# A mixture's router rewritten, its low weights kept in DRAM and loaded back by ScalarE's queue

## The chip, the cores and the metric

The kernel runs on one core of one Trainium2 chip (trn2). The metric is the device time of one launch in microseconds (us): three runs of the kernel before gave 1119.69, 1119.74 and 1122.4 us, a median of 1119.74 us. All times below are microseconds unless they are marked ns.

## What is computed

The input x has 4096 rows of 256 numbers (2 sequences of 2048). The reference, cut to what matters:

```python
x = x + attn_a(layernorm(x))   # banded attention over 64 rows, then a layer norm of its own
x = x + ffn(layernorm(x))      # mixture of 8 experts, 2 chosen per row
x = x + attn_b(layernorm(x))   # linear attention, 16 heads
x = x + ffn(layernorm(x))      # the same mixture again, with the same weights

def ffn(x):                    # E=8 experts, D=256, H=512
    logits = x @ Wg + bg
    probs = softmax(logits / 5.0)
    vals, idx = top_k(probs, 2)
    gates = vals placed at idx, divided by (their sum + 1e-9)
    h = gelu(x @ W1[e] + b1[e]);  out = h @ W2[e] + b2[e]
    return sum over e of gates[e] * out[e]
```

## The kernel before

The program is a chain of blocks. In a block each engine runs its own list of instructions, semaphores order them, and a block ends for all engines together. The blocks are: attention, then a mixture (three blocks: rows, slots, experts), then linear attention, then the second mixture (the same three).

**Split weights.** A matrix product in fp32 is made from three products of rounded parts: a number is rounded to the `F32R` type (high part), and what is left of it is the low part. `w1_hi` and `w2_hi` hold the rounded expert weights for the whole program. They are made in attention: SP loads one expert's 512 KB at a time into `stage` (L232, two halves p = 0, 1 for W1 and W2), and ScalarE rounds it (`round_weights`, L357). The low parts `w1_lo` and `w2_lo` take too much room to live through linear attention. So each mixture loads all weights once more and GpSimd subtracts (`left_by_rounding`, L630): W1 in the rows block, W2 in the slots block.

**Attention.** Eight groups g of four tiles of 128 rows. TensorE projects group g, turns the normalised rows of group g+1 (`turn`, L221) and attends for group g-1. VectorE computes means and inverse deviations (`moments`, L171 to L187, 18 tiny dependent instructions), writes the normalised rows (L214, `a_rows_sb`), normalises the attention's result (`out_rows`, L411, `n_sb`), and masks scores (L426 to L433). GpSimd's loop does, for group g, `residual(g-2)` (L510, L515: weight and add to x) and `biases(g)` (L502, L505). SP stores the finished x from there (L318).

**Rows block.** SP loads a group of x (L656), VectorE normalises it (L214), SP stores it to the table in DRAM (L660), TensorE turns it and multiplies by `wg` (L221, L743), ScalarE copies. There are two buffers for x and two for the rows, and SP's list holds for each group a store, the load of the group after the next, and a load of weights (L232).

**Slots block (the router).** VectorE works almost alone: bias, softmax, the first and second maximum of each row, gates, counts per expert from two TensorE products (L950, L951), the position of each pair (row, expert) in a sorted list of slots, and two one-hot matrices (L925, L927) in four quarters of 16 pairs. GpSimd and ScalarE multiply the smaller one by tile number and by partition number (L839, L851), and 64 TensorE products (L957) add them up into the list of rows of each slot (`idx`). Meanwhile SP loads W2, GpSimd subtracts, and at the end SP loads the biases `b1_sb`, `b2_sb` (L826, L827) and stores the gates (L829).

**Experts block.** 71 tiles of 128 slots: gather rows by `idx` (L1011), two products with gelu between, scatter-add (L1018). The change does not touch it.

The order of work comes from the order of the statements in each engine's function: no scheduler moves anything, and a DMA queue starts its transfers in the order of issue.

## Time and profile before

| | us |
|---|---|
| median of 3 runs | 1119.74 |
| the profiled execution's own time | 1120.97 |
| its span (first to last instruction) | 1119.2 |
| TensorE busy | 875.4 (78%) |
| VectorE busy | 668.5 (60%) |
| GpSimd busy | 580.1 (52%) |
| ScalarE busy | 429.5 (38%) |

The shares are averages over blocks with quite different limits. The blocks follow one another, so a block that grows or shrinks by some time moves the end by that time. Engines are named PE (TensorE), DVE (VectorE), ACT (ScalarE), POOL (GpSimd) and SP; PEclk is TensorE's granted clock as a share of 2.4 GHz. L630 is line 630 of the kernel before.

### The profile page before, as it was taken

Reading aid. Unit: us, or ns where it says so; the run is one execution under the profiler, and the core shown is the slowest. Engines: PE = TensorE matmul, PEld = TensorE weight load, DVE = VectorE, ACT = ScalarE, POOL = GpSimd, SP = SyncE. Lnnn points to the kernel's source line nnn. Section 1 sums busy time; section 2 is a strip of 40 time slices with the busy share of each in tenths; the row PEclk is TensorE's granted clock in tenths of the full one; section 3 lists DMA queues with packets and bytes.
Section 4 is the critical chain, followed back from the end, with each engine's and each line's share of the span. In section 5 each row is a group of like instructions: output and inputs, shape, how many; then the busy total and the mean of one; then the engine's idle time right before and its main releaser. Section 6 shows DMA issues by size and latency. Waiting matters only on the chain. (4 is left out here: it accounts for less than half of the span.)

```text
span 1119.2 us, 22048 instructions
## 1 busy us (share of the span) xinstructions
PE 875.4 (78%) x5428; PEld 750.0 (67%) x5429; DVE 668.5 (60%) x1656; ACT 429.5 (38%) x849; POOL 580.1 (52%) x369
## 2 busy tenths in 40 slices
PE   4999953702899999999469997957027999999996
PEld 3899952202788988888347776933026888888985
DVE  5567654398455555555277856852994555555553
ACT  2555411301445545554223332313013454554553
POOL 0265544376476777876321110024663767777764
PEclk9999986955899999999769997989557999999998
DMA  8221537761244444444340000268622444444443
GB/s 264 76 76 41 193 124 238 260 221 18 54 78 77 67 76 71 74 75 71 62 159 20 0 1 19 75 223 284 193 74 45 78 68 76 71 76 72 76 71 48
DMA packets 95297, 110.44 MB, mean 99 GB/s; under 512 B 15568, under 2 KB 83664, under 8 KB 94736
## 3 DMA queue, kind: packets, MB, share of 16 engines
q0 software_dynamic: 27264, 37.82, 20.5%
q1 hardware_dynamic: 65328, 70.19, 19.2%
q10 hardware_dynamic: 2656, 1.85, 0.7%
q8 instruction: 21, 0.34, 0.1%
q14 instruction: 28, 0.23, 0.1%
HBM read 71.01 MB, written 38.83 MB: 98 GB/s over the span
## 5 line engine op out<-in xcount | busy, mean ns | idle before, releaser
L1117 DVE TENSOR_TENSOR m_ht_lo<-m_ht,m_ht_hi 128x512 fp32r<-128x512 f32 x142 | 98.5, 693 | 151.6 <-ACT m_ht L1068 151.6
L1011 POOL DMA_INDIRECT m_xg<-row_table,m_idx x142 | 149.5, 1053 | 51.9 <-issue 46.8
L1067 ACT ACTIVATE m_ht_hi<-bank 128x512 fp32r<-128x512 f32 x142 | 85.1, 599 | 218.2 <-PE bank L1168 218.2
L630 POOL TENSOR_TENSOR m_w_lo<-m_stage,w_hi 128x1024 f32 x32 | 76.7, 2406 | 154.5 <-DMA m_stage<-in_w 154.4
L1018 POOL DMA_INDIRECT out_x<-m_y_sc,m_idx x71 | 112.7, 1588 | 61.8 <-ACT m_y_sc L1075 37.3
L1018 POOL DMA_INDIRECT sum<-m_y_sc,m_idx x71 | 112.7, 1587 | 59.5 <-ACT m_y_sc L1075 34.6
L1103 DVE TENSOR_TENSOR m_h<-bank,m_b 128x512 f32<-128x512 f32 x142 | 97.3, 685 | 25.0 <-issue 18.4
L238 PE MATMUL bank<-w_hi,m_xt_hi 128*128 x284 | 102.4, 442 | 6.8 <-issue 5.4
L238 PE MATMUL bank<-w_hi,m_ht_hi 128*128 x568 | 102.6, 303 | 2.0 <-ACT m_ht_hi L1067 1.5
L1111 DVE TENSOR_TENSOR m_y<-bank,m_b 128x256 f32<-128x256 f32 x142 | 60.2, 424 | 55.2 <-PE bank L243 54.7
L243 PE MATMUL bank<-w_hi,m_ht_lo 128*128 x568 | 91.5, 283 | 0.0
L240 PE MATMUL bank<-m_w_lo,m_ht_hi 128*128 x568 | 91.1, 282 | 0.0
L1168 PE MATMUL bank<-cst,m_h 128*128 128x128 f32 x568 | 86.9, 276 | 4.8 <-DVE m_h L1103 4.3
L243 PE MATMUL bank<-w_hi,m_xt_lo 128*128 x284 | 89.8, 398 | 0.0
L240 PE MATMUL bank<-m_w_lo,m_xt_hi 128*128 x284 | 89.7, 397 | 0.0
L1068 ACT ACTIVATE m_ht<-bank 128x512 f32<-128x512 f32 x142 | 84.2, 593 | 0.0
L238 PEld LDWEIGHTS bank<-w_hi,m_ht_hi 128*128 128x128 f32 x568 | 76.9, 189 | 3.1 <-issue 2.8
L243 PEld LDWEIGHTS bank<-w_hi,m_ht_lo 128*128 128x128 f32 x568 | 78.1, 191 | 0.3
L240 PEld LDWEIGHTS bank<-m_w_lo,m_ht_hi 128*128 128x128 f32 x568 | 77.9, 190 | 0.0
L1054 ACT ACTIVATE m_xt_hi<-bank 128x256 fp32r<-128x256 f32 x142 | 54.6, 385 | 60.3 <-PE bank L1131 44.6
L1075 ACT ACTIVATE m_y_sc<-m_y,m_xg 128x256 f32<-128x256 f32 x142 | 72.4, 510 | 3.8 <-DVE m_y L1111 3.8
L1168 PEld LDWEIGHTS bank<-cst,m_h 128*128 128x128 f32 x568 | 64.7, 141 | 9.8 <-DVE m_h L1103 8.3
(195 smaller groups left out, 1757.4 us busy)
## 6 DMA issues: line engine op xcount, KB each, us to landing
m_stage<-in_w SPq DMA_DIRECT2D x32, 512.0 KB, 4.6
a_stage<-in_w SPq DMA_DIRECT2D x16, 512.0 KB, 4.2
row_table<-m_rows_sb SPq DMA_DIRECT2D x16, 512.0 KB, 5.5
a_x_sb<-in_x SPq DMA_DIRECT2D x8, 512.0 KB, 7.2
sum<-a_x_sb SPq DMA_DIRECT2D x8, 512.0 KB, 7.0
m_x_in<-sum SPq DMA_DIRECT2D x8, 512.0 KB, 6.3
m_b<-in_b SPq DMA_DIRECT2D x2, 2048.0 KB, 8.3
b_x_sb<-sum SPq DMA_DIRECT2D x8, 512.0 KB, 3.8
```

Of the source, the lines that this page charges most:

```text
L238: pe.matmul(to, hi(k), w_hi(k), start=(k == 0), stop=False)
L240: pe.matmul(to, hi(k), w_lo(k), start=False, stop=False)
L243: mm = pe.matmul(to, lo(k), w_hi(k), start=False, stop=(k == chunks - 1))
L630: eng.tensor_tensor(of_expert(w_lo, 2 * i + p), stage[:, p, :], of_expert(w_hi, 2 * i + p).bitcast(F32), ALU.subtract).then_inc(s_lo, 1)
L1011: pool.indirect_dma_start(xg[s % RING][:, :], None, table, bass.IndirectOffsetOnAxis(idx[:, s:s + 1], 0)).then_inc(s_g[s % RING], 16)
L1018: pool.indirect_dma_start(total, bass.IndirectOffsetOnAxis(idx[:, s:s + 1], 0), y_sc[s % RING][:, :], None, compute_op=ALU.add).then_inc(s ...
L1067: act.activation(ht_hi[:, :, :], in_bank, ACT.Gelu).then_inc(f_ghi, 1)
L1068: act.activation(ht[:, :, :], in_bank, ACT.Gelu).then_inc(f_gelu, 1)
L1075: act.activation(y_sc[q][:, :], y_sb[:, :], ACT.Copy, scale=xg[q][:, ds(e + D, 1)]).then_inc(f_ys, 1)
L1103: dve.tensor_tensor(h_sb[:, :], bank[1][:, :], b1_sb[:, ds(now, 1), :].rearrange("p a n -> p (a n)"), ALU.add).then_inc(f_hb, 1)
L1117: dve.tensor_tensor(ht_lo[:, :, :], ht[:, :, :], ht_hi[:, :, :].bitcast(F32), ALU.subtract).then_inc(f_glo, 1)
L1168: mm = pe.transpose(bank[2][:, k * P:(k + 1) * P], h_sb[:, k * P:(k + 1) * P], ident)
```

## The change

1. **Low weights.** GpSimd subtracts once for both mixtures, in attention: `left_of_weights(g)` follows `biases(g)` in its loop and overwrites `stage` with the low parts. SP stores them to two new tensors in DRAM (`low`, 4.2 MB each) and only then loads the next expert into that half of `stage`. SP's stores of x are put between these.
2. **Loads of the mixture.** The rows block has no staging of W1, the slots block none of W2. Instead ScalarE issues, ahead of its first copy in the rows block, four DMAs of 2.1 MB of low weights and the two of biases (2.1 MB and 1.05 MB), all on its own queue.
3. **Router.** The gate bias is added by ScalarE in its copy of the logits (`bg_col`). Ranks, counts and positions are computed in fewer instructions. The one-hot matrices have bf16 inputs, with the 16 pairs of a quarter innermost; VectorE does the multiplication by tile number that GpSimd did; TensorE then reads both operands at a step of 16 elements. Four constants are narrowed to bf16 by GpSimd in the rows block. GpSimd does nothing in the slots block.

The diff, cut to its core:

```diff
@@ attention, SP
-                with sp.Fori(1, EXPERTS) as e:
-                    for p, w in ((0, w1), (1, w2)):
-                        sp.wait_ge(s_hi, 2 * e + p - 1)
-                        stage_weights(sp, stage, p, w, e, s_stage[p])
...
+                for e in range(EXPERTS):
+                    for p in range(2):
+                        sp.wait_ge(s_left, 2 * e + p + 1)
+                        sp.dma_start(low[p][e, :, :], stage[:, p, :]).then_inc(s_low[p], 16)
+                    if e >= 2:
+                        x_out(e - 2)
+                    if e < EXPERTS - 1:
+                        for p, w in ((0, w1), (1, w2)):
+                            sp.wait_ge(s_low[p], 16 * e + 16)
+                            stage_weights(sp, stage, p, w, e + 1, s_stage[p])
@@ attention, POOL
+                def left_of_weights(e):
+                    for q, hi in ((0, w1_hi), (1, w2_hi)):
+                        pool.wait_ge(s_hi, 2 * e + q + 1)
+                        pool.tensor_tensor(stage[:, q, :].bitcast(F32R), stage[:, q, :], of_expert(hi, e).bitcast(F32),
+                                           ALU.subtract).then_inc(s_left, 1)
...
                 with pool.Fori(2, GROUPS) as g:
                     residual(g - 2)
                     biases(g)
+                    left_of_weights(g)
@@ rows block, SP
-                for p in range(2):
-                    stage_weights(sp, stage, p, w1, p, s_stage[p])
                 with sp.Fori(0, GROUPS // 2 - 1) as i:
                     for p in range(2):
                         store(2 * i + p, p)
                         load(2 * i + p + 2, p)
-
-                        sp.wait_ge(s_lo, 2 * i + p + 1)
-                        stage_weights(sp, stage, p, w1, 2 * i + p + 2, s_stage[p])
@@ rows block, POOL
-                left_by_rounding(pool, stage, w1_lo, w1_hi, s_stage, s_lo)
+                pool.tensor_copy(cb[:, 0:P], const("before")).then_inc(s_cst, 1)
+                pool.tensor_copy(cb[:, P:2 * P], const("ones")).then_inc(s_cst, 1)
+                pool.tensor_copy(tiles_b[:, :], const("tile")).then_inc(s_cst, 1)
+                pool.tensor_copy(places[:, :, :], const("iota").unsqueeze(2).to_broadcast([P, P, PART])).then_inc(s_cst, 1)
@@ rows block, ACT
+                for i, w_lo in ((0, w1_lo), (1, w2_lo)):
+                    for h in range(2):
+                        load_low(act, i, w_lo, h * EXPERTS // 2, EXPERTS // 2, s_low[i])
+                act.dma_start(b1_sb[:, :, :], b1.partition_broadcast(P)).then_inc(s_bias, 16)
+                act.dma_start(b2_sb[:, :, :], b2.partition_broadcast(P)).then_inc(s_bias, 16)
                 copy_rows(0, 0)
@@ slots block, DVE (the choice of experts; the rest of its chain is shortened in the same way)
-                    steps.chain(dve.tensor_tensor(tmp[:, :, :], prob[:, :, :], wide(col[:, 3 + k, :]), ALU.is_equal))
-                    steps.chain(dve.tensor_tensor(tmp[:, :, :], tmp[:, :, :], by_expert(const("rank_e")), ALU.mult))
+                steps.chain(dve.scalar_tensor_tensor(tmp[:, :, :], logit[:, :, :], 0.0, rank_e, ALU.is_equal, ALU.mult))
...
-                    dve.tensor_tensor(in_slot_tile[:, p, :, :], iota[:, 0:NS1].unsqueeze(1).to_broadcast([P, PART, NS1]),
-                                      slot[:, 1, a].unsqueeze(2).to_broadcast([P, PART, NS1]), ALU.is_equal).then_inc(s_base, 1)
+                    dve.tensor_tensor(in_tile[:, p, :, :], places[:, 0:NS1, :], slot_tile[:, a].unsqueeze(1).to_broadcast([P, NS1, PART]),
+                                      ALU.is_equal).then_inc(s_tile, 1)
+                    dve.tensor_tensor(in_place[:, p, :, :], places[:, :, :], slot_place[:, a].unsqueeze(1).to_broadcast([P, P, PART]),
+                                      ALU.is_equal).then_inc(s_place, 1)
+                    dve.wait_ge(s_tile, q + 1)
+                    dve.tensor_tensor(of_pair[:, p, 0, :, :], in_tile[:, p, :, :], tiles_b[:, a].unsqueeze(1).to_broadcast([P, NS1, PART]),
+                                      ALU.mult).then_inc(s_vt, 1)
@@ slots block, PE
-                        mm = pe.matmul(bank[3][:, 0:2 * NS1], in_tile[:, q % 2, a, :], of_tile[:, q % 2, a, :, :],
+                        mm = pe.matmul(bank[3][:, 0:2 * NS1], in_place[:, q % 2, :, a],
+                                       of_pair[:, q % 2, :, :, a].rearrange("p v n -> p (v n)"),
```

Two places show what stands where. The first is GpSimd's loop in attention, one pass for one group; `n_sb` and `a_x_sb` are the residual, `lb` and `bv_sb` the biases. Before:

```order
L510 TENSOR_TENSOR n_sb<-n_sb,lw 128x1024
L512 ISA
L513 REGISTER_ALU
L515 ISA
L515 TENSOR_TENSOR a_x_sb<-a_x_sb,n_sb 128x1024
L500 ISA
L502 ISA
L502 TENSOR_TENSOR a_x_sb<-a_x_sb,lb 128x1024
L503 ISA
L505 ISA
L505 TENSOR_TENSOR v_sb<-v_sb,bv_sb 128x1024
L519 REGISTER_ALU
```

In the changed kernel the end of the same pass reads:

```order
L520 TENSOR_TENSOR a_x_sb<-a_x_sb,lb 128x1024
L521 ISA
L523 ISA
L523 TENSOR_TENSOR v_sb<-v_sb,bv_sb 128x1024
L538 REGISTER_ALU
L539 ISA
L539 TENSOR_TENSOR a_stage<-a_stage,w_hi 128x1024
L539 REGISTER_ALU
L539 TENSOR_TENSOR a_stage<-a_stage,w_hi 128x1024
L546 REGISTER_ALU
```

Two subtractions of 1024 elements stand behind the biases, in every one of the eight groups. The second place is ScalarE's list at the start of the rows block, before:

```order
L682 UNCONDITIONAL_BRANCH
L690 ACTIVATE m_turned<-bank 128x512 x4
L695 ACTIVATE m_logits_t<-bank 8x512
L706 UNCONDITIONAL_BRANCH
L706 ISA
```

and in the changed kernel:

```order
L710 UNCONDITIONAL_BRANCH
L659 DMA m_w_lo<-w_low 128x4x1024 x4
L734 DMA m_b<-in_b 128x4096
L735 DMA m_b<-in_b 128x2048
L718 ACTIVATE m_turned<-bank 128x512 x4
L723 ACTIVATE m_logits_t<-bank,bg_col 8x512
L739 UNCONDITIONAL_BRANCH
```

Six DMAs of 11.5 MB together are now issued at the block's start, on another queue than the one that carries x and the rows.

## Rows read from the trace of the kernel before

**Rows 1.** Windows by stage: us; busy PE, PEld, DVE, ACT, POOL; PEclk, DMA share, GB/s.
```profile
0.00:176.10 176.10, 138.13 (x832) 124.32 (x833) 108.88 (x421) 69.90 (x115) 75.40 (x36) 0.94 0.38 126
176.10:219.80 43.70, 29.69 (x128) 13.36 (x128) 14.24 (x50) 14.13 (x32) 18.80 (x8) 0.85 0.88 288
219.80:278.60 58.80, 8.90 (x66) 7.39 (x66) 55.27 (x62) 5.43 (x5) 36.09 (x12) 0.53 0.43 127
...
783.50:843.30 59.80, 8.89 (x66) 7.39 (x66) 56.03 (x62) 6.72 (x6) 35.78 (x12) 0.53 0.41 125
```

**Rows 2.** Timeline of DVE in the first slots stage: start, duration, instruction, idle before.
```profile
223.73 0.42 DVE L876 TENSOR_TENSOR m_tmp<-m_prob,m_col 128x256 f32<-128x256 f32 x1
224.19 2.44 DVE L877 TENSOR_TENSOR m_tmp<-m_tmp,cst 128x256 f32<-128x256 f32 x1
...
249.06 0.58 DVE L909 TENSOR_TENSOR m_pos<-bank,m_inc 128x256 f32<-128x256 f32 x1
...
251.50 0.20 DVE L914 CAST m_sloti<-m_slot 128x64 int32<-128x64 f32 x1
...
252.19 0.23 DVE L917 CAST m_slot<-m_sloti 128x128 f32<-128x128 int32 x1
252.45 1.36 DVE L925 TENSOR_TENSOR m_in_slot_tile<-cst,m_slot 128x1152 bf16<-128x1152 f32 x1
253.72 2.28 DVE L927 TENSOR_TENSOR m_in_tile<-cst,m_slot 128x2048 bf16<-128x2048 f32 x1
255.93 3.27 DVE L925 TENSOR_TENSOR m_in_slot_tile<-cst,m_slot 128x1152 bf16<-128x1152 f32 x1
...
277.31 0.20 DVE L942 CAST m_idx<-m_idxf 128x72 uint32<-128x72 f32 x1
```

**Rows 3.** Timeline of POOL in the same stretch.
```profile
223.85 4.98 POOL L630 TENSOR_TENSOR m_w_lo<-m_stage,w_hi 128x1024 f32 x2 [8.98 <-DMA m_stage<-in_w]
...
278.61 1.15 POOL L1011 DMA_INDIRECT m_xg<-row_table,m_idx  x1 [4.46 <-POOLq L782]
```

**Rows 4.** Timeline of PE in the same stretch.
```profile
263.47 2.08 PE L957 MATMUL bank<-m_of_tile,m_in_tile 128*128 128x144 bf16 x16 [3.31 <-POOL m_of_tile L839]
```

**Rows 5.** Timeline of both engines in the second slots stage.
```profile
807.41 2.34 POOL L630 TENSOR_TENSOR m_w_lo<-m_stage,w_hi 128x1024 f32 x1 [1.77 <-DMA m_stage<-in_w]
807.42 2.35 DVE L902 CAST m_e<-m_e8i 128x8 f32<-128x8 int32 x1
```

**Rows 6.** Timeline of DVE in attention, one group of rows.
```profile
116.74 0.17 DVE L171 TENSOR_TENSOR ra<-st 128x8 f32<-128x8 f32 x1
...
119.88 1.38 DVE L214 TENSOR_SCALAR a_rows_sb<-a_x_sb,mean,rs 128x256 f32<-128x256 f32 x4
121.18 1.37 DVE L411 TENSOR_SCALAR n_sb<-o_sb,mean,rs 128x256 f32<-128x256 f32 x4
```

**Rows 7.** Timeline of POOL in attention, four instructions of its loop.
```profile
57.67 2.37 POOL L510 TENSOR_TENSOR n_sb<-n_sb,lw 128x1024 f32<-128x1024 f32 x1 [12.63 <-DVE n_sb L411]
...
114.10 2.41 POOL L505 TENSOR_TENSOR v_sb<-v_sb,bv_sb 128x1024 f32 x1
122.63 2.36 POOL L510 TENSOR_TENSOR n_sb<-n_sb,lw 128x1024 f32<-128x1024 f32 x1 [6.12 <-DVE n_sb L411]
...
152.77 2.35 POOL L510 TENSOR_TENSOR n_sb<-n_sb,lw 128x1024 f32<-128x1024 f32 x1 [5.35 <-DVE n_sb L411]
```

**Rows 8.** Timeline of PE in attention: the turn of the next rows.
```profile
122.93 1.04 PE L221 MATMUL bank<-cst,a_rows_sb 128*128 128x128 f32 x8
```

**Rows 9.** DMA queues from 9 to 10 us: packets, MB, share of 16 engines.
```profile
q1 hardware_dynamic: 104, 0.31, 77.5%
q10 hardware_dynamic: 105, 0.09, 26.3%
```

**Rows 10.** Timeline of DVE in the first rows stage.
```profile
198.08 1.38 DVE L214 TENSOR_SCALAR m_rows_sb<-m_x_in,mean,rs 128x256 f32<-128x256 f32 x4 [2.89 <-DMA m_x_in<-sum]
...
211.27 1.38 DVE L214 TENSOR_SCALAR m_rows_sb<-m_x_in,mean,rs 128x256 f32<-128x256 f32 x4 [3.08 <-DMA m_x_in<-sum]
```

More of the change, by code:

```diff
@@ L151, in _program @@
     acc1 = nc.dram_tensor("sum_1", [TOKENS + SPARE, D], F32).ap()
+    low = [nc.dram_tensor(f"w{i + 1}_low", [EXPERTS, P, KC * HID], F32).ap() for i in range(2)]
     def tiled(dram, g, width):
@@ L274, in attention @@
             s_hi = sem("a_weights_rounded")
+            s_left = sem("a_weights_left")
+            s_low = [sem(f"a_low_out{p}") for p in range(2)]
             s_zero = sem("a_zeroed")
@@ L647, in mixture_rows @@
             s_out = [sem(f"m{n}_rows_out{p}") for p in range(2)]
-            s_stage = [sem(f"m{n}_w1_staged{p}") for p in range(2)]
-            s_lo = sem(f"m{n}_w1_left")
+            s_cst = sem(f"m{n}_narrow_constants")
             block = c.enter_context(nc.Block())
@@ L663, in _ @@
                     load(p, p)
-                for p in range(2):
-                    stage_weights(sp, stage, p, w1, p, s_stage[p])
                 with sp.Fori(0, GROUPS // 2 - 1) as i:
@@ new lines, in mixture_slots @@
+            gates = sb(f"m{n}_gates", [P, TILES, EXPERTS], c=c)
+            best = sb(f"m{n}_best", [P, 2, TILES], c=c)
+            rank = sb(f"m{n}_rank", [P, 2, TILES], c=c)
+            e2 = sb(f"m{n}_second_exp", [P, TILES], c=c)
+            total_e = sb(f"m{n}_exp_sum", [P, TILES], c=c)
+            share = sb(f"m{n}_share", [P, 2, TILES], c=c)
+            hot = sb(f"m{n}_hot", [P, 2, TILES, EXPERTS], BF16, c=c)
+            at = sb(f"m{n}_at", [P, 2, TILES, EXPERTS], c=c)
+            start = sb(f"m{n}_start", [P, EXPERTS, TILES], c=c)
@@ L911, in _ @@
-                for k, hot in ((0, first), (1, second)):
-                    steps.chain(dve.tensor_tensor(hot[:, :, :], hot[:, :, :], pos[:, :, :], ALU.mult))
-                    steps.chain(dve.tensor_reduce(slot[:, 0, k * TILES:(k + 1) * TILES], hot[:, :, :], AX.X, ALU.add))
-                steps.chain(dve.tensor_copy(sloti[:, 0, :], slot[:, 0, :]))
-                steps.chain(dve.tensor_scalar(sloti[:, 1, :], sloti[:, 0, :], 7, None, ALU.logical_shift_right))
-                steps.chain(dve.tensor_scalar(sloti[:, 2, :], sloti[:, 0, :], P - 1, None, ALU.bitwise_and))
@@ new lines, in _ @@
+                steps.chain(dve.tensor_tensor(tmp[:, :, :], hot[:, 1, :, :], wide(share[:, 1, :]), ALU.mult))
+                dve.tensor_tensor(gates[:, :, :], gates[:, :, :], tmp[:, :, :], ALU.add).then_inc(s_gates, 1)
+                counts = bank[1][:, 0:TILES * EXPERTS + 1]
+                dve.wait_ge(s_cnt, 1)
+                dve.wait_ge(s_zero, 1)
+                steps.chain(dve.tensor_tensor_scan(start[:, :, :].rearrange("p e t -> p (e t)"), counts[:, 0:TILES * EXPERTS],
+                                                   const("seg"), 0.0, ALU.add, ALU.mult))
@@ new lines, in _ @@
+                for k in range(2):
+                    steps.did(dve.tensor_tensor(at[:, k, :, :], hot[:, k, :, :], pos[:, :, :], ALU.mult))
+                steps.wait()
+                steps.chain(dve.tensor_reduce(slot[:, :], at[:, :, :, :].rearrange("p k t e -> p (k t) e"), AX.X, ALU.add))
+                steps.chain(dve.tensor_scalar(whole[:, :], slot[:, :], 1.0 / P, 0.5 / P - 0.5, ALU.mult, ALU.add))
+                steps.chain(dve.tensor_scalar(whole[:, :], whole[:, :], WHOLE, None, ALU.add))
@@ L951, in _ @@
-                pe.matmul(bank[1][:, 0:TILES * EXPERTS], cb[:, P:2 * P], flat, start=True, stop=True).then_inc(s_cnt, 1)
+                pe.wait_ge(s_zero, 1)
+                for k in range(2):
+                    pe.wait_ge(s_hot, k + 1)
+                    flat = hot[:, k, :, :].rearrange("p t e -> p (t e)")
+                    pe.matmul(bank[0][:, 0:TILES * EXPERTS], cb[:, 0:P], flat, start=(k == 0), stop=(k == 1))
+                    mm = pe.matmul(bank[1][:, 1:TILES * EXPERTS + 1], cb[:, P:2 * P], hot[:, k, :, :].rearrange("p t e -> p e t"), start=(k == 0), stop=(k == 1))
```

217 lines of the change are left out of this document (101 added, 116 removed).

## Prediction

> **What bounds the kernel now.** I read the busy time by stage first, then the timelines of the stages that the change touches, and the DMA queues last. Since the blocks follow one another, a stage's change in length is the end's.
>
> Attention lasts 176.1 us with PE busy for 138.1 of them [rows 1]. Between 40 and 140 us PE has no idle time; one group takes about 16 us [rows 7]. The others have slack: POOL ends its pass for a group at 116.51 (114.10 + 2.41) and gets its next work at 122.63, when DVE's `n_sb` ends at 122.55 [rows 6, 7]. DVE's `a_rows` ends at 121.26 and PE wants it for the turn at 122.93: slack 1.7 us [rows 6, 8].
>
> The rows stage (43.7 us) is bound by DMA: share 0.88, 288 GB/s, while DVE waits 2.9 to 3.1 us for x in each group [rows 1, 10]. Its last rows are normalised from 211.27; 8.5 us of work follow before the stage ends at 219.8.
>
> The slots stage (58.8 us and 59.8 us) is DVE's chain, 55.3 us busy [rows 1]. Much of that is not work. A 128x256 operation takes 0.42 us, and 2.44 us when it starts while a POOL subtraction runs, in this case from 223.85 [rows 2, 3]. The size doesn't matter: a cast of 8 numbers that started 0.01 us behind a POOL subtraction took 2.35 us, POOL's 2.34 [rows 5]. So a DVE operation that reads two SBUF tensors, or a cast like this one, waits until the POOL instruction has ended. The first L925 took 1.36 us, the second one, with POOL at its multiplication (L839), 3.27 us [rows 2].
>
> **Term 1, the slots stages: less by 63 us.** POOL is idle there now, so every DVE instruction costs its free price. Counted from the diff: 18 operations of 256 numbers start 0.46 us apart (0.42 and a gap) [rows 2], 8.3 us; three larger ones (`pos` 0.58, the scan and the sum of 512 numbers about 0.7 each), 2.0 us; 14 of 8 to 64 numbers at 0.2, 2.8 us; two memsets, 0.2 us. Together 13.3 us, where now 32.6 us pass (219.8 to 252.45).
>
> Then four quarters of 1152, 2048 and 1152 numbers. No row has a DVE operation of two bf16 inputs. Bounds: at the price of rows 2, less the 0.08 us by which they overlap, 1.27 + 2.20 + 1.27 = 4.74 us for a quarter. The other bound is the slope of the casts: 0.23 us for 128 numbers and 0.20 for 64 [rows 2] are 0.5 ns per number, half of L927's slope to L925 (0.92 us for 896 numbers). With a start cost of 0.16 us, 1152 numbers take 0.73 us and 2048 take 1.19: 2.5 us for a quarter. I take 2.5, because the casts, like the new operations, move packed data, and L925 reads fp32 with a step of 0: 9.9 us against 19.0. The Trainium skill (VectorE: DVE Perf Modes, What auto-detection actually checks) says that a two-input operation yields two results per cycle where all its tensors are 16-bit with step 1; that would give an estimate of 2.5 us too, while no run shows it.
>
> PE needs 2.08 us for a quarter [rows 4], less than DVE, and ends 2.1 us behind DVE's last piece. That hides the five operations for `expert` and `order` (2.2 us). Three last operations and the waits, 1.0 us; from the last one to the first gather, 1.3 us as now (277.31 to 278.61) [rows 2, 3]. Sum 13.3 + 9.9 + 2.2 + 1.0 + 1.3 = 27.7 us. From 58.8 and 59.8: -31.1 and -32.1.
>
> **Term 2, attention: more by 26 us.** The subtraction that left the slots stage now stands in POOL's loop behind `biases(g)`: two pieces of 2.35 to 2.4 us (the pair of rows 3 took 4.98). Nothing waits for POOL itself, so it looks free. But DVE begins `moments` at 116.74, 0.23 us after POOL's biases end at 116.51 [rows 6, 7], which is just when the pair would run. Let T be the end of `n_sb`. POOL's four instructions of about 2.4 us take until T+9.7, the pair until T+14.6. DVE arrives at about T+9; its first sum or two slip in between two POOL instructions, the rest stand until T+14.6. Then the chain needs 3.0 us more, and 2.7 us for `a_rows` and `n_sb` (119.88 to 122.55) [rows 6]: the next `n_sb` ends at T+20.4, where PE's cycle is 16. PE waits in `turn`. POOL's work starts at `n_sb`, so the loop POOL, DVE, POOL closes on itself and becomes the bound.
>
> Six distances between `n_sb` ends are stretched: from the first `n_sb` to the seventh, 95.1 us in total now, as POOL's L510, which starts within 0.1 us of each, goes from 57.67 to 152.77 [rows 7]; the last two are without `a_rows`. By the loop they are 4 x 20.4 + 2 x 19.1 = 119.8, +24.7. Group 0's pair runs from 31.8 and delays `moments` there by 4.6 us, of which PE sees 1.3. Sum +26. Bounds: +13 if DVE is held once per group and not twice, +30 if the stores and reloads of `stage` hold ACT up too. Those I cost at nothing: the later reload lands some 24 us behind T, ACT wants it at T+23.4, and PE's new wait of 4 us covers that. If attention were still bound by PE, each us of it would count.
>
> **Term 3, the rows stages: more by 21 us each.** SP no longer moves weights there, 4.2 MB less of 12.6. But ACT's queue carries 11.5 MB from the start, and its contiguous runs are long: 4 KB for the low weights, 16 and 8 KB for the biases, where x and the rows have runs of 1 KB. How two queues share the engines is shown at 9 to 10 us: 104 packets of SP's and 105 of ACT's, 0.31 and 0.09 MB [rows 9]. They take turns by the packet, not by the byte. So SP gets one byte in five. At 405 GB/s (both queues of [rows 9]) ACT's 8.4 MB take 26 us and the biases 8 us more; with the 2 us until data flow, 36 us have passed and SP has moved 2.35 MB. The last load of x is SP's 14th transfer of 0.524 MB, at 7.3 MB. The 5.0 MB left go alone: now three transfers take 4.4 us (198.08 to 211.27, three groups) [rows 10], 357 GB/s, or 14 us; with only two loads in flight their latency adds some, and I take 18 to 19 us. x is in at 55 us instead of 35.2, +20, and +1 for a PE that waited longer and starts the last products at a lower clock (0.85 over this stage, 0.53 in the next [rows 1]). The bounds: +8 if bytes were shared equally, +24 if SP alone is limited by its latency. ACT's six issues (about 0.45 us each) lie ahead of its first copy, which waits for x in any case. POOL's four casts can hold `moments` for some 3 us, also under that wait. Should x come early, these would be next.
>
> **Term 4.** The bias column is 8 numbers where there was a broadcast to 128 partitions, the last DMA that the first block waits for: -0.5 us (0 to -1).
>
> **Sum.** 26 + 42 - 63.2 - 0.5 = +4.3 us on the profiled execution's 1120.97, or, as that one is 1.2 us above the median, 1119.74 + 4.3 = 1124 us. A measurement can tell about 0.3%, 3.4 us, from no change. So two large debts nearly cancel a large gain, with a slightly slower kernel as the likeliest: 1124, and 1116 to 1132 if the mechanisms are right and only their sizes off.
>
> **Rivals.** (a) *Not slower: x isn't held back.* If the rows' loads get half of the bytes, or nearly all, the last x lands some 43 us into the stage, +9 with the tail, twice: 1124 - 24 = 1100. It decides as soon as a rows stage costs less than 17 us. For it: in that stretch both queues had little left, and they ran side by side only briefly [rows 9]. Against it: the counts, 104 and 105, at bytes of 3.4 to 1.
> (b) *The collision in attention is half as long.* If DVE's tiny operations all pass between the two POOL instructions, +13: 1111. Against it: the cast of 8 numbers that stood for a whole subtraction [rows 5].
> (c) *The slots stage gives less, slower.* At 4.74 us for a quarter it is 9.1 us longer, twice: 1142. Or PE becomes its bound, because both its operands are now read at a step of 32 bytes. L909 reads its input at a step and took 0.58 us against 0.42 for 256 numbers, 0.6 ns more per number [rows 2]; on 144 columns and 16 products that makes 3.5 us for PE's quarter, over DVE's 2.5, +4 to +5 per stage: 1133. For it: nothing now reads so; against it: PE runs at half its clock there (0.53) [rows 1]. The Trainium skill (Advanced Engine Details and Errata, SBUF Cachelines) says that an access pattern needs two hits on each 16-byte line for full speed, which would speak for this rival; no row shows it for PE.
> (d) *ACT waits for `stage`* longer than PE does for the rows: +10 more, 1134.
>
> **How the numbers follow.** Forecast 0.42, (a) 0.22, (b) 0.11, (c) 0.20, (d) 0.05. Within the forecast case a tenth is faster, a third the same, the rest slower. Faster: 0.04 + 0.22 + 0.11 = 0.37; same 0.14; slower 0.49. The range goes from (a), 1099, to (c), 1142.
>
> **What would show it.** A slots stage of 28 us with no DVE operation of 256 numbers above 0.6 us; attention ending near 202 us, with `n_sb` ends 20 us apart and PE idle about 4 us ahead of each turn; rows stages of 64 us in which the first four loads of x land at about 9, 16, 30 and 40 us. The forecast is wrong if x arrives every 4 us from the start, if attention keeps its 16 us per group, or if a quarter of the one-hot part takes more than 3 us.

## The result, and the profile after

The changed kernel takes **1136.03 us** (median of 4 runs, 1135.41 to 1138.45) against 1120.42 us for the kernel before in the same comparison: ratio **1.0151**, 95% interval 1.0131 to 1.0171. It is slower by 1.5%. The prediction was 1124 us with a range of 1099 to 1142, and 1116 to 1132 if only the sizes were off. So the sign held and the time lies in the range, but it missed the narrower span, and one mechanism did not hold: in the slots stages TensorE became the bound, which the prediction had as rival (c). That term accounts for most of the distance.

The profiled execution took 1135.41 us and its span is 1133.3, 14.1 us longer than the 1119.2 before. Windows by stage of the changed kernel, with the columns of [rows 1] (attention, rows, slots, experts, linear attention, rows, slots; the last stage, the second experts block, takes 277.9 us):

```profile
0.00:199.90 199.90, 144.96 (x832) 129.72 (x833) 137.85 (x421) 70.28 (x115) 112.84 (x52) 0.91 0.45 153
199.90:262.40 62.50, 32.84 (x128) 14.74 (x128) 16.06 (x50) 14.83 (x32) 2.54 (x4) 0.70 0.87 319
262.40:297.40 35.00, 18.95 (x68) 9.68 (x68) 24.80 (x57) 5.67 (x6) 0.01 (x1) 0.53 0.06 4
297.40:574.40 277.00, 255.46 (x1704) 226.91 (x1704) 146.01 (x284) 133.71 (x285) 191.43 (x142) 0.97 0.42 69
574.40:756.60 182.20, 148.57 (x800) 127.73 (x800) 127.62 (x443) 51.26 (x89) 20.36 (x9) 0.91 0.17 55
756.60:820.40 63.80, 33.62 (x128) 14.99 (x128) 16.03 (x50) 14.90 (x32) 2.54 (x4) 0.68 0.85 313
820.40:855.40 35.00, 18.84 (x68) 9.63 (x68) 24.80 (x57) 6.95 (x7) 0.01 (x1) 0.55 0.06 4
```

| stage | before | after | difference | forecast |
|---|---|---|---|---|
| attention | 176.1 | 199.9 | +23.8 | +25.5 (terms 2 and 4) |
| rows, first and second | 43.7, 43.4 | 62.5, 63.8 | +39.2 | +42 |
| slots, first and second | 58.8, 59.8 | 35.0, 35.0 | -48.6 | -63.2 |
| the other three together | 737.4 | 737.1 | -0.3 | 0 |
| span | 1119.2 | 1133.3 | +14.1 | +4.3 |

**Attention.** The timeline of POOL, from one `n_sb` to the next, with the new pair in line L539:

```profile
99.52 2.36 POOL L528 TENSOR_TENSOR n_sb<-n_sb,lw 128x1024 f32<-128x1024 f32 x1 [5.86 <-DVE n_sb L429]
...
109.11 4.74 POOL L539 TENSOR_TENSOR a_stage<-a_stage,w_hi 128x1024 fp32r<-128x1024 f32 x2
119.78 2.37 POOL L528 TENSOR_TENSOR n_sb<-n_sb,lw 128x1024 f32<-128x1024 f32 x1 [5.94 <-DVE n_sb L429]
```

and DVE's in the same pass:

```profile
111.27 0.25 DVE L176 TENSOR_TENSOR ra<-st 128x8 f32<-128x8 f32 x1
111.44 2.43 DVE L177 TENSOR_TENSOR rb<-st 128x8 f32<-128x8 f32 x1
...
117.03 1.38 DVE L219 TENSOR_SCALAR a_rows_sb<-a_x_sb,mean,rs  x4 [0.31 <-DVE rs L192]
118.32 1.38 DVE L429 TENSOR_SCALAR n_sb<-o_sb,mean,rs 128x256 f32 x4
```

The first operation of `moments` (L176) falls between the two subtractions; the second (L177) stands for 2.43 us, until the pair ends at 113.85 (109.11 + 4.74). `n_sb` ends 5.85 us after that, at 119.70, and POOL starts over. The distance is 20.26 us; over all six distances, from 58.70 to 176.91, it is 118.2 us in total, where it was 95.1 [rows 7] and 119.8 was forecast. PE waited 2.5, 3.9, 1.0 and 3.3 us for `a_rows_sb` ahead of its turns at 77.95, 98.28, 118.47 and 138.25 us, where the prediction had about 4 each time. It was also busy for longer, 145.0 us against 138.1 for the same 832 instructions, at a granted clock of 0.91 against 0.94.

**Rows.** The times at which DVE gets its groups of x, in the first rows stage:

```profile
207.29 1.38 DVE L219 TENSOR_SCALAR m_rows_sb<-m_x_in,mean,rs 128x256 f32<-128x256 f32 x4 [1.90 <-DMA m_x_in<-sum]
213.81 1.38 DVE L219 TENSOR_SCALAR m_rows_sb<-m_x_in,mean,rs 128x256 f32<-128x256 f32 x4 [5.14 <-DMA m_x_in<-sum]
226.97 1.42 DVE L219 TENSOR_SCALAR m_rows_sb<-m_x_in,mean,rs 128x256 f32<-128x256 f32 x4 [11.77 <-DMA m_x_in<-sum]
239.50 1.38 DVE L219 TENSOR_SCALAR m_rows_sb<-m_x_in,mean,rs 128x256 f32<-128x256 f32 x4 [11.12 <-DMA m_x_in<-sum]
```

Counted from the stage's start at 199.9 these are 7.4, 13.9, 27.1 and 39.6 us (forecast 9, 16, 30, 40). The DMA queues from 206 to 236 us (packets, MB, share of 16 engines) show why: both queues moved nearly the same number of packets, and ScalarE's (q10) moved five times the bytes of SP's (q1).

```profile
q10 hardware_dynamic: 2089, 10.24, 83.6%
q1 hardware_dynamic: 2083, 2.07, 19.7%
```

ScalarE's timeline at the start of that stage:

```profile
199.95 6.43 ACTq L659 DMA_DIRECT2D m_w_lo<-w_low  x4
206.41 6.89 ACTq L734 DMA_DIRECT2D m_b<-in_b  x1
213.33 1.56 ACTq L735 DMA_DIRECT2D m_b<-in_b  x1
214.93 1.08 ACT L718 ACTIVATE m_turned<-bank 128x512 f32<-128x512 f32 x2 [29.24 <-issue]
```

**Slots.** The timelines of DVE and of PE in the first slots stage (262.43 to 297.38):

```profile
262.43 0.06 DVE L877 MEMSET bank<- 128x1 f32 x1 [7.66 <-PEq L664]
...
275.41 0.76 DVE L940 TENSOR_TENSOR m_in_tile<-m_places,m_slot_tile 128x1152 bf16<-128x1152 bf16 x1
276.09 1.22 DVE L942 TENSOR_TENSOR m_in_place<-m_places,m_slot_place 128x2048 bf16<-128x2048 bf16 x1
277.22 0.76 DVE L945 TENSOR_TENSOR m_of_pair<-m_in_tile,m_tiles 128x1152 bf16<-128x1152 bf16 x1
277.89 0.76 DVE L940 TENSOR_TENSOR m_in_tile<-m_places,m_slot_tile 128x1152 bf16<-128x1152 bf16 x1
...
282.58 0.76 DVE L940 TENSOR_TENSOR m_in_tile<-m_places,m_slot_tile 128x1152 bf16<-128x1152 bf16 x1 [2.13 <-PE bank L976]
...
295.51 0.23 DVE L957 SCALAR_TENSOR_TENSOR m_idxf<-bank,cst 128x72 f32<-128x72 f32 x1 [3.98 <-PE bank L976]
```

```profile
278.08 17.32 PE L976 MATMUL bank<-m_of_pair,m_in_place 128*128 128x144 bf16 x64 [9.75 <-DVE m_of_pair L945]
```

The chain reaches the first one-hot matrix in 12.98 us (forecast 13.3), and a quarter costs DVE 2.48 us (277.89 - 275.41; forecast 2.5). But PE needs 17.32 us for its 64 products without a pause, 4.33 us per quarter where [rows 4] show 2.08, at a granted clock of 0.50 (the lower level, 1.2 GHz) as before. DVE waits for it in the third and the fourth quarter and at the end. The stage adds up to 12.98 + 2.67 (DVE's first quarter) + 17.32 + 0.87 (the three last operations and the wait ahead of them) + 1.11 (to the first gather) = 34.95 us.

### The profile page after: what moved, and what is told of

It is laid out like the page before. It is cut to its first block and busy times, and to the rows that moved or that the text cites. A ratio compares the mean times of both kernels' runs of the same rounds, so it can differ in the third digit from the quotient of the medians.

```text
span 1133.3 us, 21799 instructions
## 1 busy us (share of the span) xinstructions
PE 909.2 (80%) x5432; PEld 761.0 (67%) x5433; DVE 639.4 (56%) x1646; ACT 431.4 (38%) x851; POOL 517.5 (46%) x353
## 3 DMA queue, kind: packets, MB, share of 16 engines
q1 hardware_dynamic: 54256, 55.51, 14.9%
## 5 line engine op out<-in xcount | busy, mean ns | idle before, releaser
L1031 POOL DMA_INDIRECT m_xg<-row_table,m_idx x142 | 153.9, 1084 | 233.7 <-issue 137.2
L226 PE MATMUL bank<-cst,m_rows_sb 128*128 128x128 f32 x128 | 24.5, 354 | 77.1 <-DVE m_rows_sb L219 77.1
L226 PEld LDWEIGHTS bank<-cst,m_rows_sb 128*128 128x128 f32 x128 | 19.4, 183 | 81.7 <-DVE m_rows_sb L219 62.2
```

The lines of the kernel that those rows point to most:

```text
L1031: pool.indirect_dma_start(xg[s % RING][:, :], None, table, bass.IndirectOffsetOnAxis(idx[:, s:s + 1], 0)).then_inc(s_g[s % RING], 16)
```

## The experiments

Experiments 1 to 8 start from the changed kernel (1136.03 us). Those with one execution are read by their stages, each from its first instruction to that of the next, rather than by their total.

**1 to 3: which operand costs, and what step is free.** The edits are on the layout of the one-hot matrices.

```diff
@@ moving_flat (DVE's and ScalarE's writes follow)
-            of_pair = sb(f"m{n}_of_pair", [P, 2, 2, NS1, PART], BF16, c=c)
+            of_pair = sb(f"m{n}_of_pair", [P, 2, PART, 2, NS1], BF16, c=c)
@@ stationary_flat
-            in_place = sb(f"m{n}_in_place", [P, 2, P, PART], BF16, c=c)
+            in_place = sb(f"m{n}_in_place", [P, 2, PART, P], BF16, c=c)
@@ pe_step8
+            G = 4
-            in_place = sb(f"m{n}_in_place", [P, 2, P, PART], BF16, c=c)
+            in_place = sb(f"m{n}_in_place", [P, 2, PART // G, P, G], BF16, c=c)
-            of_pair = sb(f"m{n}_of_pair", [P, 2, 2, NS1, PART], BF16, c=c)
+            of_pair = sb(f"m{n}_of_pair", [P, 2, PART // G, 2, NS1, G], BF16, c=c)
```

> In the changed kernel 16 products of the one-hot part take 4.33 us (17.32 us for 64), where they took 2.08 us before. Here only the moving operand is laid out pair by pair, so that TensorE reads its 144 columns one behind the other; the stationary one keeps its step of 32 bytes. Theory M (the moving operand's step costs): 16 products take 2.1 us again. Rival S (the stationary operand's step costs): they stay at 4.3 us. Rival B (both cost): about 3.2 us. VectorE pays for it: it reads one input at a step of 32 bytes and the other at a step of 0, and I expect 1.36 us instead of 0.76 us for 1152 numbers, as in the kernel before. A quarter is then VectorE's, 3.9 us; the first slots stage takes 33 to 34 us by M (35.0 us in the changed kernel), 36 us by S.

> The counterpart: only the stationary operand is laid out pair by pair, the moving one keeps its step of 32 bytes. Theory M: 16 products stay at 4.3 us, and the slots stage takes 36 us, since VectorE's 2048 numbers take 2.3 us instead of 1.22 us in the first quarter. Rival S: 2.1 us, slots stage 32 us. Rival B: 3.2 us.

> Both operands are laid out in groups of 4 pairs, so that TensorE reads them at a step of 8 bytes instead of 32, and VectorE writes runs of 4 numbers. If what TensorE pays depends on how many numbers it finds within 16 bytes, 16 products take 2.1 us, VectorE's quarter of 2.5 us (if its price stays 0.76 and 1.22 us) is the bound again, and each slots stage takes 28 us instead of 35.0, so that the whole takes 1136 - 14 = 1122 us. Rival: any step costs the same, 4.3 us and 1136 us. Second rival: VectorE's operations lose their price in runs of 4 (1.36 and 2.28 us, a quarter of 5.0 us): stages of 37 us, 1140 us.

The timeline of `moving_flat`, DVE and PE:

```profile
280.95 2.40 DVE L940 TENSOR_TENSOR m_in_tile<-m_places,m_slot_tile 128x1152 bf16<-128x1152 bf16 x1
...
284.40 1.35 DVE L945 TENSOR_TENSOR m_of_pair<-m_in_tile,m_tiles 128x1152 bf16<-128x1152 bf16 x1
...
281.14 2.11 PE L976 MATMUL bank<-m_of_pair,m_in_place 128*128 128x144 bf16 x16 [11.78 <-DVE m_of_pair L945]
```

Of `stationary_flat`:

```profile
282.44 3.83 DVE L942 TENSOR_TENSOR m_in_place<-m_places,m_slot_place 128x2048 bf16<-128x2048 bf16 x1
...
281.95 4.32 PE L976 MATMUL bank<-m_of_pair,m_in_place 128*128 128x144 bf16 x16 [12.33 <-DVE m_of_pair L945]
```

Of `pe_step8`:

```profile
281.22 0.76 DVE L948 TENSOR_TENSOR m_in_tile<-m_places,m_slot_tile 128x1152 bf16<-128x1152 bf16 x1
281.39 2.28 PE L984 MATMUL bank<-m_of_pair,m_in_place 128*128 128x144 bf16 x16 [0.21 <-issue]
```

Theory M is shown, at a granted clock of 0.50 in all these products. With the moving operand packed and the stationary one at 32 bytes, 16 products take 2.11 us; the other way round 4.32 us. So the whole loss lies with the 144 moving columns, 0.14 us of the 0.27 us of a product. Packing an operand completely moves the loss to DVE: 2.40 us for 1152 numbers (one input at a step of 32 bytes, the other at 0), 1.35 with only the step of 0, and 3.83 us for 2048, the reads at a step of 32 bytes dearer than I expected (1.36 and 2.3). The first slots stages took 36.0 us (`moving_flat`, 33 to 34 expected) and 39.8 us (`stationary_flat`, 36 expected). With groups of 4 pairs both are satisfied: PE 2.28 us, DVE's 0.76 unchanged, slots stages of **27.3 and 27.2 us** (the forecast's 27.7), and 1122.21 us in all (ratio to the kernel before 1.0004, 0.9985 to 1.0024): 13.8 us less than the changed kernel, as expected.

**4: GpSimd's pair shortened.** Stores, reloads and waits are unchanged.

```diff
-                        pool.tensor_tensor(stage[:, q, :].bitcast(F32R), stage[:, q, :], of_expert(hi, e).bitcast(F32),
+                        pool.tensor_tensor(stage[:, q, 0:32].bitcast(F32R), stage[:, q, 0:32], of_expert(hi, e)[:, 0:32].bitcast(F32),
```

> In attention each of GpSimd's two subtractions per group works on 32 numbers of a row instead of 1024. The other 992 of each half stay whole, so that the low weights are not those of the reference; SP's stores and reloads of the stage and all waits stay as they are. Theory (GpSimd's time closes the loop with VectorE's moments): the results of VectorE for the residual are 16 us apart again instead of 20.2 us, and the rows stage begins at 176 to 178 us instead of 199.9 us. Rival (the chain of store, reload and rounding holds ScalarE up): it stays between 190 and 200 us. The whole takes 1113 us by the theory.

POOL's timeline, to be held against the one above:

```profile
90.17 2.36 POOL L528 TENSOR_TENSOR n_sb<-n_sb,lw 128x1024 f32<-128x1024 f32 x1 [6.03 <-DVE n_sb L429]
...
99.79 0.47 POOL L539 TENSOR_TENSOR a_stage<-a_stage,w_hi 128x32 fp32r<-128x32 f32 x2
106.32 2.35 POOL L528 TENSOR_TENSOR n_sb<-n_sb,lw 128x1024 f32<-128x1024 f32 x1 [6.06 <-DVE n_sb L429]
```

The distance is 16.15 us and attention ends at 175.2: 24.7 us less than in the changed kernel, from 4.3 us less per pair. The whole, 1112.48 us, lost 23.6. So the chain of stores and reloads, which is unchanged here, costs nothing that can be seen, and the pair's time is the term. (This kernel leaves 992 of every 1024 low weights unsubtracted, so its result isn't the reference's; it only shows where time goes.)

**5 and 6: the pair in pieces, and the pair elsewhere.**

```diff
@@ pair_in_pieces
-                        pool.tensor_tensor(stage[:, q, :].bitcast(F32R), ...
+                        for i in range(8):
+                            ins = pool.tensor_tensor(stage[:, q, c].bitcast(F32R), ...
@@ pair_before_biases
                     residual(g - 2)
-                    biases(g)
                     left_of_weights(g)
+                    biases(g)
```

> The changed kernel with each of GpSimd's subtractions in attention split into 8 instructions of 128 numbers. Theory: an operation of VectorE waits only to the end of GpSimd's instruction, so that one of its tiny operations gets through per piece of 0.35 us, and moments pass beside the pair: the distance of 20.2 us shrinks by 1 to 3 us, though the pieces take more time in sum (5.6 us instead of 4.8). Attention 190 us (186 to 196) instead of 199.9, whole 1126 us. Rival: the port is lost for as long as GpSimd has work, pieces or not: 21 us apart, attention 205 us, 1141 us.

> The changed kernel with GpSimd's pair of subtractions ahead of the biases of the same group, not behind them. Theory (a closed loop: from VectorE's n_sb all six GpSimd instructions, 14.5 us, then the rest of moments and n_sb, 5.8 us): the place within the loop makes no difference, the distance stays 20.2 us and attention 200 us (198 to 204), 1136 us. Rival (only the instructions that stand right beside moments count, and the pair's two are the ones that hold it): with the biases there instead, attention shrinks by a few us. Rival (PE waits for the biased v, which now comes 4.8 us later): above 206 us, 1142 us or more.

Attention took 201.5 and 203.1 us. For the pieces my expectation was wrong in its outcome. POOL's timeline:

```profile
109.31 6.75 POOL L542 TENSOR_TENSOR a_stage<-a_stage,w_hi 128x128 fp32r<-128x128 f32 x16
119.96 2.35 POOL L529 TENSOR_TENSOR n_sb<-n_sb,lw 128x1024 f32<-128x1024 f32 x1 [3.90 <-DVE n_sb L430]
```

From the end of the last piece (116.06) to POOL's next start only 3.9 us pass, where 5.93 passed (113.85 to 119.78): part of `moments` did get through between the pieces. But 16 pieces take 6.75 us instead of 4.74, and that eats it: the distance is 20.26 us again. The pair's other place gives a distance of 20.29 us (103.49 to 123.78), so within the loop it doesn't matter which POOL instruction meets `moments`. Its attention is 3 us longer all the same, because its first `n_sb` comes at 62.60 us instead of 58.70, and I did not look for the reason.

**7 and 8: the loads elsewhere.** The six DMAs are issued by SP behind its last store of rows; in the second kernel ScalarE also issues the stores.

```diff
@@ loads_behind_rows, SP in the rows block
                 for p in range(2):
                     store(GROUPS - 2 + p, p)
+                for i, w_lo in ((0, w1_lo), (1, w2_lo)):
+                    for h in range(2):
+                        load_low(sp, i, w_lo, h * EXPERTS // 2, EXPERTS // 2, s_low[i])
+                sp.dma_start(b1_sb[:, :, :], b1.partition_broadcast(P)).then_inc(s_bias, 16)
+                sp.dma_start(b2_sb[:, :, :], b2.partition_broadcast(P)).then_inc(s_bias, 16)
@@ stores_by_act, ScalarE ahead of copy_rows
+                    act.wait_ge(s_rows, GT * g + GT)
+                    act.dma_start(tiled(table, g, ROW)[:, :, 0:D], rows[:, p, :, :]).then_inc(s_out[p], 16)
```

> The changed kernel with the four loads of low weights and the two of biases issued by SP behind its last store of rows, instead of by ScalarE ahead of everything. If the rows stages are long because ScalarE's long packets take turns with SP's short ones, a rows stage now takes 36 us (34 to 40), against 62.5 and 63.8, and the slots stages stay at 35, since 11.5 MB at 400 GB/s are in 29 us after they are issued, about 7 us ahead of the slots stage: 1136 - 54 = 1082 us. Rival: the 11.5 MB cost their transfer time wherever they stand, so that what the rows stages lose the slots stages win: slots stages of 50 us or more, 1110 us. Second rival: x arrives at the pace of its own two buffers, and a rows stage takes 44 us as before: 1098 us.

> The run with the loads behind the rows (1101.75 us, rows stages 46.3 and 45.1) once more, with the stores of the rows issued by ScalarE, so that the load of the next x doesn't stand in SP's queue behind 0.52 MB of rows. Theory (a rows stage without weights is set by the turnaround of its two buffers, in which store and load follow one another in one queue): a turnaround shrinks by 1 to 1.5 us of 7, and a rows stage takes 41 us (39 to 43): 1093 us. Rival (the engines' time for x and rows together sets it): unchanged, 45 us and 1101 us.

`loads_behind_rows` took 1101.75 us (ratio 0.9821, 0.9796 to 0.9846), 34.3 us less than the changed kernel. Rows stages: 46.3 and 45.1 us; slots stages unchanged at 34.9, although some 7 of the 11.5 MB were moved under the first of them. The theory on the turns holds, and the rival that the bytes cost their time anywhere falls. But 36 us wasn't reached, nor the total of 1082. The timelines of SP and ScalarE at the end of the first rows stage (206.82 to 253.17) show what the rest is:

```profile
239.03 3.06 SPq L659 DMA_DIRECT2D m_w_lo<-w_low  x4
242.13 9.16 SPq L701 DMA_DIRECT2D m_b<-in_b  x1
251.34 1.22 SPq L702 DMA_DIRECT2D m_b<-in_b  x1
...
245.48 0.20 ACT L733 ACTIVATE m_logit<-bank 128x32 f32<-128x32 f32 x1 [0.42 <-PE bank L784]
```

The rows' own work ends at 245.7, 38.9 us into the stage. The block ends at 253.17, 0.6 us after SP has issued its last DMA: one issue lasted 9.16 us. `stores_by_act` took 1110.18 us in its one execution (1093 expected), and its stages stayed at 46.3 and 47.6 us. Their length can't decide the question, since in the first of them too the last issue ends only 0.6 us ahead of the stage. What decides it is DVE's last group of rows: it came 31.5 us into the stage, against 30.4 in `loads_behind_rows`, as DVE waited 1.8 to 3.0 us for the rows' stores instead of for x. So nothing was gained by the stores' other queue. Both kernels had attention at 205 to 207 us in the profiled execution (for `loads_behind_rows` 1110.54 us, the longest of its five). No edit explains this: the distances were as in the changed kernel, but the first `n_sb` came at 65.8 and 63.8 us instead of 58.7, and I leave it open.

**9: the router alone.** Attention, staging and subtractions are those of the kernel before; the router is that of the change, in groups of 4 pairs, with two scratch tensors laid over others.

```diff
@@ against pe_step8
-                    left_of_weights(g)
...
-                        load_low(act, i, w_lo, h * EXPERTS // 2, EXPERTS // 2, s_low[i])
...
+                left_by_rounding(pool, stage, w1_lo, w1_hi, s_stage, s_lo)
...
+                left_by_rounding(pool, stage, w2_lo, w2_hi, s_stage, s_lo)
```

> The kernel before with the router of the change alone (with the one-hot operands in groups of 4 pairs): the low weights are computed twice by GpSimd in the mixtures and loaded as in the kernel before, and attention is as before. GpSimd's eight subtractions stand beside the new chain of VectorE in the slots stage. Theory: what the slots stage gave came for a half from the shorter list, for the other half from GpSimd's silence; with the subtractions back, a slots stage takes 44 us (before 58.8, in the variant with a step of 8 bytes 27.7): 1120 - 29 = 1091 us. Rival (the shorter list does it all): 28 to 30 us, 1062 us. Rival (GpSimd's silence does it all): 55 us or more, 1113 us.

It took **1093.12 us** (0.9740, 0.9713 to 0.9767), as expected; the slots stages took 44.1 and 42.1 us. GpSimd's silence is worth 15 to 17 us per stage on the new chain, the shorter chain 15 to 18 us (58.8 and 59.8 before). So part 3 of the change, with its one-hot layout mended, is a gain of 2.6% by itself; with the layout as it stood it was not run alone. Parts 1 and 2, which bring the silence, cost more (63 us, see the table above) than it gives (32 us). The timeline of POOL and DVE shows what stands behind a subtraction, operations on 32 and on 8 numbers:

```profile
225.85 4.83 POOL L639 TENSOR_TENSOR m_w_lo<-m_stage,w_hi 128x1024 f32 x2 [9.24 <-DMA m_stage<-in_w]
226.00 0.42 DVE L894 TENSOR_REDUCE m_rank<-m_tmp 128x32 f32<-128x256 f32 x1
...
228.84 1.90 DVE L899 SCALAR_TENSOR_TENSOR m_exp_sum<-m_exp_sum,m_second_exp 128x32 f32<-128x32 f32 x1
...
232.76 4.70 POOL L639 TENSOR_TENSOR m_w_lo<-m_stage,w_hi 128x1024 f32 x2 [2.08 <-DMA m_stage<-in_w]
233.45 0.17 DVE L913 TENSOR_TENSOR m_count<-m_start,bank 128x8 f32<-128x8 f32 x1
233.65 1.48 DVE L915 TENSOR_SCALAR m_tiles_needed<-m_count 128x8 f32<-128x8 f32 x1
235.16 2.33 DVE L916 TENSOR_SCALAR m_tiles_needed<-m_tiles_needed 128x8 f32<-128x8 f32 x1
```

**10 to 12: a version that keeps the gains.** Attention as in the kernel before, groups of 4 pairs; GpSimd subtracts all weights in the first rows block, SP stores the low parts during the first experts block, and the second mixture loads them behind its rows. Then the weights are loaded straight into the buffers of the low parts, and last the biases are issued in the slots block.

```diff
@@ subtract_in_rows, SP in the rows block of the first mixture, for each group
                     load(2 * i + p + 2, p)
+                    for h, w in ((0, w1), (1, w2)):
+                        sp.wait_ge(s_left[h], e)
+                        stage_weights(sp, stage, h, w, e, s_stage[h])
@@ subtract_in_rows, SP in the experts block of the first mixture
+                    if s % 4 == 2 and s // 4 < 2 * EXPERTS:
+                        sp.dma_start(low[i][e, :, :], ...).then_inc(s_kept, 16)
@@ in_place_in_rows
-                        sp.wait_ge(s_left[h], e)
-                        stage_weights(sp, stage, h, w, e, s_stage[h])
+                        sp.dma_start(lo[:, e, :, :].bitcast(F32), w[e, :, :].rearrange("(c p) n -> p c n", p=P)).then_inc(s_in[e], 16)
@@ biases_in_slots, SP at the end of the rows block
-                sp.dma_start(b1_sb[:, :, :], b1.partition_broadcast(P)).then_inc(s_bias, 16)
-                sp.dma_start(b2_sb[:, :, :], b2.partition_broadcast(P)).then_inc(s_bias, 16)
@@ biases_in_slots, SP at the start of the slots block
+                sp.dma_start(b1_sb[:, :, :], b1.partition_broadcast(P)).then_inc(s_bias, 16)
+                sp.dma_start(b2_sb[:, :, :], b2.partition_broadcast(P)).then_inc(s_bias, 16)
```

> A version put together from what the runs have shown: attention as in the kernel before; the first mixture loads both weights in its rows stage, where GpSimd makes all sixteen subtractions; SP stores the low parts to DRAM during the first experts stage, one piece of 512 KB in every fourth tile; the second mixture loads them behind its last store of rows, as in the run with the loads behind the rows; the one-hot operands are in groups of 4 pairs. By the terms as measured: attention 176, first rows stage 48 (16.8 MB at 360 GB/s), slots stages 28 and 29, second rows stage 36, experts 278 and 277, linear attention 183, and 1.5 around the span: 1056 us. Rival: GpSimd's subtractions outlast the loads, or hold VectorE's normalisation up, and the first rows stage takes 60 us: 1068 us. Rival: the stores delay the gathers in the experts stage by 10 us: 1066 us.

> The version with the subtractions in the first rows stage (1079.79 us, first rows stage 64.0) with the weights loaded straight into the buffers of the low parts, where GpSimd subtracts in place, so that SP's list has no wait for GpSimd. Theory (the wait for a free half of the stage held back x, which stands behind it in SP's list): the stage is now bound by its 16.8 MB, 2.1 MB per group at 370 GB/s or 5.7 us, and takes 54 us (51 to 57): 1079.8 - 10 = 1070 us. Rival (GpSimd's sixteen subtractions, 38 us of work, hold VectorE's rows or the end of the stage up): 60 us or more, 1076 us.

> The last version (1073.38 us; rows stages 55.5 and 43.9, slots stages 27.6 and 27.2) with the two loads of biases issued at the start of SP's list in the slots block instead of at the end of its list in the rows block. In the trace of the version with the loads behind the rows, ScalarE's last copy ends at 245.7 us, but the slots stage begins at 253.1, 0.6 us after SP's issue of the biases (9.16 and 1.22 us long) has ended. Theory (an issue lasts until the queue has room, and a block ends with its last list): the second rows stage takes 37.5 us (36 to 39), the first stays at 55, where GpSimd's last subtraction ends it, and the slots stages stay at 27 to 29: 1073.4 - 6 = 1067 us. Rival (the issue only coincides with the end, the rows' own work or their stores set it): 44 us and 1073 us. Rival (the loads now end after the router): second slots stage 33 us, nothing gained.

| | us | ratio to before (95%) | rows | slots |
|---|---|---|---|---|
| subtract_in_rows | 1079.79 | 0.9628 (0.9605 to 0.9650) | 64.0, 44.4 | 27.3, 27.3 |
| in_place_in_rows | 1073.38 | 0.9589 (0.9557 to 0.9622) | 55.5, 43.9 | 27.6, 27.2 |
| biases_in_slots | 1069.30 | 0.9529 (0.9507 to 0.9552) | 55.3, 39.2 | 27.6, 29.0 |

In the first, the rows stage took 64.0 us where I expected 48. The timeline of SP:

```profile
184.23 2.58 SPq L237 DMA_DIRECT2D m_stage<-in_w  x2
187.11 0.40 SPq L670 DMA_DIRECT2D row_table<-m_rows_sb  x1
187.71 0.37 SPq L666 DMA_DIRECT2D m_x_in<-sum  x1
191.74 3.34 SPq L237 DMA_DIRECT2D m_stage<-in_w  x2
```

Rows that were ready stood in SP's list behind the wait for a subtraction. The whole missed its 1056 us by 24: 16 us in this stage, and 8 in the second rows stage (44.4 us against 36), which ends behind its long issues as in experiment 7. Without the wait for the subtraction the stage takes 55.5 us (54 expected), and its end is now POOL's last subtraction, at 230.67 (221.42 + 9.25), 0.4 us ahead of the next stage:

```profile
221.42 9.25 POOL L708 TENSOR_TENSOR m_w_lo<-m_w_lo,w_hi 128x1024 fp32r<-128x1024 f32 x4 [1.05 <-DMA m_w_lo<-in_w]
```

With the biases' issue moved out of the block, the second rows stage fell from 43.9 to 39.2 us (37.5 expected). It now ends with the rows' own work: ScalarE's last copy is over at 759.39 and the next stage begins at 759.66. Of the 4.7 us, 1.8 came back in the slots stage after it. The medians differ by 4.1 us, where 6 were expected. The last version beats the kernel before by 4.7% and the changed kernel by 66.7 us.

## Why the prediction was right or wrong

**Term 1, slots: DVE's part right, the bound wrong.** Chain 12.98 us against 13.3, DVE's quarter 2.48 against 2.5, no operation that waits for POOL: all as forecast. The step that failed is "PE needs 2.08 us for a quarter", taken from [rows 4], where PE read both operands packed, and with it the overlap, PE hidden behind DVE. A quarter takes PE 4.33 us, and PE, not DVE, sets the end: 2.67 + 17.32 us stand where the sum has 9.9 + 2.2. That is 7.9 us more, and the other terms give 0.6 back. Each stage lost 7.3 us of its gain, 14.6 us in all. The prediction's own sign of being wrong, a quarter above 3 us, came true. Rival (c) had named this cause, with a chance of 0.20 against 0.42 for the forecast, and with 3.5 us for PE's quarter. Its total of 1133 us is nearer to the 1136 measured than the forecast of 1124. That price of 3.5 us came from an operation of another engine, L909 of DVE, and was 0.8 us too low. `pe_step8` removes this one step and gives stages of 27.3 us and a total of 1122.2 us, 1.8 us from the forecast of 1124. The row on which I relied spoke of the operation, not of its access pattern; the pattern was in the diff.

The measured 0.76 us for 1152 and 1.22 us for 2048 packed bf16 numbers settle DVE's quarter at 2.48 us; that is 0.51 ns per number, half of the 1.03 between L925 and L927 in [rows 2]. The trace agrees with the two results per cycle that the prediction cites from the Trainium skill (VectorE: DVE Perf Modes, What auto-detection actually checks). On PE, 16 products cost 4.33 us with the operands at a step of 32 bytes, 2.27 with both at 8, and 2.11 with the moving one packed. The Trainium skill (Advanced Engine Details and Errata, SBUF Cachelines) asks for two hits on each 16-byte line, which a step of 8 bytes just gives; the trace agrees for the moving operand. For the stationary one, `moving_flat` shows no loss at 32 bytes.

**Term 2, attention: the mechanism right (+23.8 against +25.5 with term 4).** Experiment 4 shows that the pair's time is the cause, and 5 and 6 agree with the closed loop: the pair's place within it changes nothing, and what the pieces let through they cost in length. Details were off without changing the sum. DVE reaches `moments` 11.75 us after `n_sb` (99.52 to 111.27), not about 9; the prediction's own rows had 9.9 before the change (116.74, with 116.51 as T+9.7). So only one operation is held, and the loop is as long as forecast even so. The bound of +13 "if DVE is held once per group and not twice" was worked out wrongly: what counts is until when DVE is held, not how often. From the pair's end to the next `n_sb` it is 5.85 us, as forecast (3.0 + 2.7). The forecast of 26 took four distances at 20.4 and two at 19.1; they were 20.57, 20.25, 20.26, 19.78, 18.92 and 18.43. Rivals (b) and (d) fall.

**Term 3, rows: the mechanism right (+39.2 against +42).** 2089 packets against 2083, and x at 7.4, 13.9, 27.1 and 39.6 us; the last x is in 53.5 us into the stage (253.39), where the forecast had 55. Rival (a) falls. Two parts of the working were wrong and did not show in the sum, which was luck. ScalarE's six issues took 14.9 us (199.95 to 214.89), not 0.45 each; they ended 6 us after PE had begun to turn the first rows, under the wait for x. And x without company isn't as fast as I had it: in `loads_behind_rows` the rows' work alone takes 38.9 us, for 8.4 MB. So W1's 4.2 MB, which stood in the stage before, had cost it at most 4.8 us (43.7 - 38.9).

**Term 4 and the rest.** The bias column can't be told from noise: the kernels with it and without the full pair in attention (experiments 4 and 9 to 12) end it at 174.7 to 175.8 us, and the one trace of before at 176.1. Linear attention took 2.3 us less and the second experts stage 2.0 more. The runs scatter by that much (180.0 to 184.6 and 275.9 to 279.9 us), so no cause is looked for.

**The balance.** "Two large debts nearly cancel a large gain" was the forecast. Debts of 63.0 us against a gain of 48.6 is the result: the debts some 5 us smaller, the gain 14.6 us smaller. That the time still fell within the range owes to the range's width, which rival (c) had set.

## What to carry to other kernels

When a layout is turned for the good of one engine, price it on the one that reads it next, at its own step, not by its row of before. A layout in small groups may serve both. A transfer or a subtraction moved off the critical engine is not free: ask which loop it lengthens, which queue it takes turns with, and whose list waits while it is issued. If a change is a bundle, time its parts: here one part, with its layout mended, was worth -28 us, and the bundle +16.
